# Key tiles added on VectorE ahead of the denominators' product, and the router's logits with operands swapped, in the attention stage of a decoder block

**Trace summary.** One profiled execution on the slowest core, in us unless ns is written; L12 is line 12 of the kernel. 1 busy time (PEld: TensorE's weight loads), 2 busy tenths in 40 slices (PEclk: granted clock), 3 DMA queues, 4 the chain that ended last, 5 costly groups with the idle time before them and its releaser, 6 DMA issues. The chain is left out here.

```text
span 2508.8 us, 48016 instructions
## 1 busy us (share of the span) xinstructions
PE 2397.1 (96%) x16966; PEld 2121.4 (85%) x16966; DVE 1495.2 (60%) x2609; ACT 1213.9 (48%) x1952; POOL 654.9 (26%) x1047
## 2 busy tenths in 40 slices
PE   6999999999998799999999993899999999999998
PEld 5999999999997688888888872688898888888887
DVE  6887887887886466666667676534333333334332
ACT  6665665665663445444444444244444443434442
POOL 3111111111113454545454521203031120303031
PEclk9999999999999899999999995999999999999999
DMA  4111111111114767676767642315242343414230
GB/s 135 42 37 44 51 35 45 50 35 45 50 38 141 195 169 205 163 192 175 187 180 189 177 114 97 113 68 136 77 113 80 101 119 95 113 68 119 80 90 21
DMA packets 237796, 262.29 MB, mean 105 GB/s; under 512 B 71258, under 2 KB 161370, under 8 KB 237521
## 3 DMA queue, kind: packets, MB, share of 16 engines
q1 hardware_dynamic: 196400, 237.48, 33.0%
q0 software_dynamic: 41120, 21.67, 4.6%
HBM read 183.73 MB, written 68.80 MB: 101 GB/s over the span
## 5 line engine op out<-in xcount | busy, mean ns | idle before, releaser
L2785 DVE TENSOR_TENSOR d_h_l<-d_hf,d_h_h 128x616 fp32r<-128x616 f32 x124 | 99.2, 800 | 389.7 <-ACT d_h_h L2592 389.7
L2490 PE MATMUL d_psH<-d_xgT_h,d_w_l 128*128 128x308 f32 x1024 | 314.7, 307 | 3.7 <-ACT d_hf L2647 2.3
L2647 ACT ACTIVATE d_hf<-d_psH,d_b1c 128x308 f32<-128x308 f32 x256 | 130.8, 518 | 386.0 <-PE d_psH L2492 385.1
L2491 PE MATMUL d_psH<-d_xgT_l,d_w_h 128*128 128x308 f32 x1024 | 311.5, 304 | 0.0
L2492 PE MATMUL d_psH<-d_xgT_h,d_w_h 128*128 128x308 f32 x1024 | 311.3, 304 | 0.0
L439 PE MATMUL a_psP<-s_xnT_h,s_w_l 128*128 128x256 f32 x1024 | 297.1, 290 | 7.5 <-ACT a_zs L691 2.7
L440 PE MATMUL a_psP<-s_xnT_l,s_w_h 128*128 128x256 f32 x1024 | 290.5, 284 | 0.0
L441 PE MATMUL a_psP<-s_xnT_h,s_w_h 128*128 128x256 f32 x1024 | 289.9, 283 | 0.0
L2443 POOL DMA_INDIRECT out_dram<-d_ob,d_to x35 | 91.7, 2620 | 597.0 <-ACT d_ob L2664 588.4
L2490 PE MATMUL d_psO<-d_w_h,d_h_l 128*123 128x512 f32 x620 | 244.2, 394 | 0.0
L2492 PE MATMUL d_psO<-d_w_h,d_h_h 128*123 128x512 f32 x620 | 244.0, 394 | 0.0
(11 more groups left out here) (479 smaller groups left out, 6145.5 us busy)
## 6 DMA issues: line engine op xcount, KB each, us to landing
d_w<-in_W_dram SPq DMA_DIRECT2D x64, 1024.0 KB, 6.1
b_qst<-qs_d SPq DMA_DIRECT2D x48, 512.0 KB, 6.9
b_kst<-ks_d SPq DMA_DIRECT2D x96, 256.0 KB, 4.2
s_raw<-in_x_dram SPq DMA_DIRECT2D x16, 512.0 KB, 3.5
s_xres<-in_x_dram SPq DMA_DIRECT2D x16, 512.0 KB, 3.6
x_d<-s_xres SPq DMA_DIRECT2D x16, 512.0 KB, 2.8
s_raw<-in_ctxT_dram SPq DMA_DIRECT2D x16, 512.0 KB, 6.6
b_xa<-x_d SPq DMA_DIRECT2D x16, 512.0 KB, 7.7
```

The lines of the kernel that those rows point to most:

```text
L2490: pe.matmul(out, lo_w, hi_x, start=first, stop=False)
L2491: pe.matmul(out, hi_w, lo_x, start=False, stop=False)
L2647: act.activation(hf[:, m % 2, n * HALF:(n + 1) * HALF], psH[n][:, 0:HALF], ACT.Silu, bias=b1c[par][:, m:m + 1]).then_inc(silu_s, 1)
L2785: dve.tensor_tensor(out, a, b_, ALU.subtract).then_inc(done, 1)
```

**Timings so far.**

- median of 3 runs: 2509.89 us (2509.68 to 2515.21)
- profiled execution, its own time: 2510.38 us
- its span: 2508.8 us
- PE, PEld busy: 2397.1 us (96%), 2121.4 us (85%)
- DVE, ACT, POOL busy: 1495.2 (60%), 1213.9 (48%), 654.9 us (26%)
- attention stage: about 840 to 1520 us of the span

**Computes.**

```python
def _L0_xattn_ref(q, v, k, Wq, bq, Wk, bk, Wv, bv, Wo, bo):
    ...
    scores = jnp.einsum('bhqd,bhkd->bhqk', qh, kh) / jnp.sqrt(jnp.asarray(DK, qh.dtype))
    probs = jax.nn.softmax(scores, axis=-1)
    ctx = jnp.einsum('bhqk,bhkd->bhqd', probs, vh)
    concat = ctx.transpose(0, 2, 1, 3).reshape(b, s, h)
    return concat @ Wo.T + bo

def _L0_ffn_ref(x_btd, Wr, br, W1, b1, W2, b2):
    ...
    probs = jax.nn.softmax(x @ Wr + br, axis=-1)      # 8 experts
    gates, ids = jax.lax.top_k(probs, K)
    ...

x = x + _L0_xattn_ref(_layernorm(x, axis=-1), ctx_1024, ctx_1024, ...)
x = x + _L0_ffn_ref(_layernorm(x, axis=-1), ...)
```

**Modification.** In `pv`, VectorE first adds the two key tiles of `PT` (`add_keys`, 128 x 1024), into the buffer `xn` or `xn3`, and `ones` is multiplied with the sum; in `ending` only groups 1 and 2 do so. In the router, `wr` padded to 32 columns is the stationary operand and `xn3T` moves, in four strips of partitions; VectorE copies this to SBUF, and a second product with `fold` adds the strips and turns them back. As `xn` also holds `xn3T`, ScalarE's copy into it waits for group 1's products. The store of `xn3` is issued earlier on the queue. `cf_s` counts three in place of two for each group.

```diff
-        sel = sb("sel", [P, G])
+        sel, fold = sb("sel", [P, G]), sb("fold", [P, NE])
+        rows_a, rows_b = (t[:].rearrange("p t d -> p (t d)").rearrange("p (g s) -> p g s", g=G) for t in (xn, xn3))
+        def summed(b, j):
+            return rows_a if j % 2 or second(b) and j == 0 else rows_b
+        def added(j):
+            return j in (1, 2)
...
                     for n in range(2):
                         store(ks_d, tk_st, KD, range(2 * n, 2 * n + 2))
+                        if prev2 and n == 0:
+                            sp.wait_ge(ln3, 7 * (b - 1))
+                            sp.dma_start(xn3_v[b - 2], xn3[:]).then_inc(xn3_st, 16)
...
                 def v_tile(t):
...
                     for kk in range(KD):
+                        if prev2 and t and kk == 1:
+                            fold_logits()
                         mm = split_mm(v_bank(b, t)[:], cx_h[:, kk, c], cx_l[:, kk, c], w_h[2][:, kk, :], w_l[2][:, kk, :],
                                       kk == 0, kk == KD - 1)
...
                 def pv(hb, j, v):
...
-                    for half_, w in enumerate((V[v], None)):
-                        for kt in range(TT):
-                            for h in range(G):
-                                c = slice((G * j + h) * DK, (G * j + h + 1) * DK)
-                                mm = pe.matmul(psV[h * DK:(h + 1) * DK, half_ * S:(half_ + 1) * S],
-                                               ones[:] if w is None else w[:, kt, c], PT[:, j % 2, h, kt, :],
-                                               start=kt == 0, stop=kt == TT - 1)
+                    for kt in range(TT):
+                        for h in range(G):
+                            c = slice((G * j + h) * DK, (G * j + h + 1) * DK)
+                            pe.matmul(psV[h * DK:(h + 1) * DK, 0:S], V[v][:, kt, c], PT[:, j % 2, h, kt, :],
+                                      start=kt == 0, stop=kt == TT - 1)
+                    pe.wait_ge(cf_s, 3 * (KD * hb + j) + 1)
+                    for h in range(G):
+                        mm = pe.matmul(psV[h * DK:(h + 1) * DK, S:2 * S], ones[:], summed(hb + 1, j)[:, h, :], start=True, stop=True)
                     mm.then_inc(pv_mm, 1)
...
                 def logits():
...
-                    for t in range(TT):
-                        for kk in range(KD):
-                            mm = pe.matmul(psV[:, t * NE:(t + 1) * NE], xn3T[:, kk, t * P:(t + 1) * P], wr[:, kk, :],
-                                           start=kk == 0, stop=kk == KD - 1)
+                    for kk in range(KD):
+                        mm = pe.matmul(psV[kk * DK:(kk + 1) * DK, 0:S], wr[:, kk, :], xn3T[:, kk, :], start=True, stop=True)
+                    mm.then_inc(r_mm, 1)
+
+                def fold_logits():
+                    pe.wait_ge(lg_s, 2 * (b - 2) + 1)
+                    for t in range(TT):
+                        mm = pe.matmul(psV[:, S + t * NE:S + (t + 1) * NE], xn3T[:, 0, t * P:(t + 1) * P], fold[:], start=True, stop=True)
                     mm.then_inc(r_mm, 1)
...
                 if prev2:                                  # ScalarE
                     act.wait_ge(r_tp, b - 1)
+                    if prev:
+                        act.wait_ge(pv_mm, KD * (b - 1) + 2)
                     copy(xn3T, psT[:], r_cp)
...
+                def add_keys(hb, j):                       # VectorE
+                    dve.wait_ge(exp_s, U * hb + 2 * j + 2)
+                    if j == 2 and prev2:
+                        dve.wait_ge(xn3_st, 16 * (b - 1))
+                    dve.tensor_tensor(summed(hb + 1, j), PT[:, j % 2, :, 0, :], PT[:, j % 2, :, 1, :], ALU.add).then_inc(cf_s, 1)
...
+                if prev2:
+                    add_keys(b - 2, KD - 1)
                 if prev:
                     row_max(0, 0)
...
                 if prev2:
                     x2(0)
+                if prev:
+                    add_keys(b - 1, 0)
+                if prev2:
                     x2(1)
...
                     ctx_lo(b - 1, 0)
+                    add_keys(b - 1, 1)
                     row_max(3, 0)
...
+                if prev2:
+                    dve.wait_ge(r_mm, 2 * (b - 2) + 1)
+                    dve.tensor_copy(xn3T[:, 0, :], psV[:, 0:S]).then_inc(lg_s, 1)
+                if prev:
+                    add_keys(b - 1, 2)
```

More of the change, by code:

```diff
@@ L71, in __init__ @@
         self.bqc, self.bkc, self.bvc = sb("bqc", [P, KD]), sb("bkc", [P, KD]), sb("bvc", [P, KD])
-        self.wr, self.brb = sb("wr", [P, KD, NE]), sb("brb", [P, NE])
+        self.wr, self.brb = sb("wr", [P, KD, 32]), sb("brb", [P, NE])
         self.w_ld, self.w_hi, self.w_lo = [sem(f"w_ld{i}") for i in range(2)], sem("w_hi"), sem("w_lo")
@@ L1055, in attention_phase @@
         MADE = 10
+        FOLD = MADE + 4 + KD
         ione, grows = sb("ione", [P, NE], I32), sh.raw[:, 4 * EARLY * NE:(4 * NE + 5) * EARLY]
@@ L1089, in attention_phase @@
         xnl = sh.raw[:].rearrange("p (t d) -> p t d", t=TT)
+        def added(j):
+            return j in (1, 2)
+        elg = PT[:, 0, 0, 0, :]
         def ctx_parts(hb):
@@ L1193, in body @@
                         next_context(b)
-                if prev2:
-                    sp.wait_ge(ln3, 7 * (b - 1))
-                    sp.dma_start(xn3_v[b - 2], xn3[:]).then_inc(xn3_st, 16)
             def ending():
@@ L1319, in ones_rows @@
                 g.tensor_copy(iof[:], ione[:]).then_inc(setup, 1)
+                g.memset(wr[:, :, NE:], 0.0).then_inc(setup, 1)
+                g.memset(fold[:], 0.0).then_inc(setup, 1)
+                for kk in range(KD):
+                    pool.wait_ge(setup, MADE + 4 + kk)
+                    g.affine_select(out=fold[:], in_=fold[:], compare_op=ALU.not_equal, fill=1.0, base=-DK * kk,
+                                    pattern=[[-1, NE]], channel_multiplier=1).then_inc(setup, 1)
             def ending():
@@ L1459, in pv @@
                     pe.wait_ge(exp_s, U * hb + 2 * j + 2)
-                    wait(pe, cf_s, 2 * (KD * hb + j))
+                    wait(pe, cf_s, 3 * (KD * hb + j))
                     if j == 0:
@@ L1464, in pv @@
                     if j == 2 and prev2:
-                        pe.wait_ge(lg_s, b - 1)
-                    for half_, w in enumerate((V[v], None)):
-                        for kt in range(TT):
-                            for h in range(G):
-                                c = slice((G * j + h) * DK, (G * j + h + 1) * DK)
-                                mm = pe.matmul(psV[h * DK:(h + 1) * DK, half_ * S:(half_ + 1) * S],
-                                               ones[:] if w is None else w[:, kt, c], PT[:, j % 2, h, kt, :],
-                                               start=kt == 0, stop=kt == TT - 1)
+                        pe.wait_ge(lg_s, 2 * (b - 1))
+                    for kt in range(TT):
[6 more added lines that the diff above has]
+                        mm = pe.matmul(psV[h * DK:(h + 1) * DK, S:2 * S], ones[:], summed(hb + 1, j)[:, h, :], start=True, stop=True)
                     mm.then_inc(pv_mm, 1)
@@ L1478, in out_proj @@
                     if t:
-                        pe.wait_ge(cf_s, 2 * KD * (b - 1))
+                        pe.wait_ge(cf_s, 3 * KD * (b - 1))
                     elif cur:
@@ L1505, in logits @@
                     if prev:
-                        pe.wait_ge(cf_s, 2 * (KD * (b - 1) + 2))
+                        pe.wait_ge(cf_s, 3 * (KD * (b - 1) + 2))
                     else:
                         pe.wait_ge(x2_s, 2 * (b - 1))
+                    if isinstance(b, int) and b == 2:
+                        pe.wait_ge(setup, FOLD)
+                    for kk in range(KD):
+                        mm = pe.matmul(psV[kk * DK:(kk + 1) * DK, 0:S], wr[:, kk, :], xn3T[:, kk, :], start=True, stop=True)
+                    mm.then_inc(r_mm, 1)
+                def fold_logits():
+                    pe.wait_ge(lg_s, 2 * (b - 2) + 1)
                     for t in range(TT):
-                        for kk in range(KD):
-                            mm = pe.matmul(psV[:, t * NE:(t + 1) * NE], xn3T[:, kk, t * P:(t + 1) * P], wr[:, kk, :],
-                                           start=kk == 0, stop=kk == KD - 1)
+                        mm = pe.matmul(psV[:, S + t * NE:S + (t + 1) * NE], xn3T[:, 0, t * P:(t + 1) * P], fold[:], start=True, stop=True)
                     mm.then_inc(r_mm, 1)
@@ L1634, in pv @@
                     pe.wait_ge(exp_s, U * hb + 2 * j + 2)
-                    pe.wait_ge(cf_s, 2 * (KD * hb + j))
+                    pe.wait_ge(cf_s, 3 * (KD * hb + j))
                     if j == 0:
                         pe.wait_ge(v_cp, 2 * B)
-                    for half_, w in enumerate((V[hb % 2], None)):
+                    for kt in range(TT):
+                        for h in range(G):
+                            c = slice((G * j + h) * DK, (G * j + h + 1) * DK)
```

(61 more changed lines are left out.)

**Outcome.** The kernel now needs 0.98% more time.

The kernel became slower. It takes 2536.36 us (median of 4 runs, 2533.2 to 2536.59) against 2510.9 us for the kernel before (the median with a fourth run beside the three above); the ratio is 1.0098, 95% interval 1.0086 to 1.011. The forecast was 2481 us.

The account below looks back on a forecast made before the run. TensorE, busy for all 559 us from 903 to 1462 us, was taken as the bound. From 2509.9 us, 38 us saved and 8 us of new waits gave 2480 us; the prediction was 2481 us, range 2472 to 2494.

Parts of the forecast that it names:

- Work taken off TensorE comes off the end, unless a wait takes its place: In the stage from 903 to 1462 us, TensorE is the bound, so its savings shorten the kernel: 38 us gross.
- the 28 us forecast for the denominators: In `pv`, the denominators' half shrinks to eight instructions, saving about 0.45 us in each of some 62 groups.
- the 10 us for the logits: In the router, logits of 1.70 us become strips and a fold product, saving 0.7 us in each of 14 batches.
- The size of the saving on TensorE: In `pv` about 0.45 us a group; in the router, strips 0.45 us and fold product 0.42 us for 1.70 us.
- VectorE should still keep up: Four adds and a copy in each batch raise VectorE's load from 28.8 to about 34 us of a 41 us batch.
- The new waits: Around group 1's add and product, then ScalarE's copy into `xn3T` and `max_rows(2)`: 0.6 us a batch, 8 us in all.
- The rival named in the prediction: All four adds between an exponential and a waiting TensorE: 4.9 us added against 2.5 saved, 2544 us; slower had chance 0.04.

**Why the prediction was wrong.**

**The main cause.** The change adds four 1.22 us additions a batch to VectorE, and new steps to the router, and what it takes off TensorE in exchange is worth nothing. Runs of parts show both. With the denominators' product halved on TensorE and nothing added elsewhere, the kernel took 2513.4 us against 2511.2. With the router's part alone it took 2516.7, 5.3 us slower. With both parts and the additions cut to one column it took 2520.2, and with their full length 2536.4: 16 of the 25 us are the length of the additions, and the other 9 stay although TensorE has less to do.

**"Work taken off TensorE comes off the end, unless a wait takes its place": this step failed, by all of the 28 us forecast for the denominators and the 10 us for the logits.** It was read from TensorE being busy for all of the 559 us from 903 to 1462 us. That says that TensorE never waited; it doesn't say that others had room. Three chains arrived just as TensorE did. One runs through the queue and ScalarE: the load of q, the store of a k tile behind it, ScalarE's seventh projection tile, a copy, the third group's maxima, then TensorE. Before, that tile started at 1197.93 us, 10.43 us after the load of q was issued, and TensorE's next product that needs the chain at 1200.58; ScalarE waited there for the store in every batch already (32.4 us in 13). With the product halved the tile started 10.4 to 11.8 us after the load; TensorE waited 7.1 us for it in 11 of 13 batches, 3.7 us more for the maxima behind it, and 3.4 us for the third tile of q, held in the same way by a store of q. The second is ScalarE's exponential and copy of V's first half ahead of V's second tile: 2.35 us from the product that starts it, where the logits' 1.70 us filled the gap without remainder. The third is GpSimd's, up to the first group's maxima: 0.2 us of room.

**Where a batch's time goes** can be read from the traces in three legs, from one issue of the load of q to the next, in the mean of 11 or 12 batches. The first ends when ScalarE starts the seventh projection tile, the second when it starts the first tile of the next batch, the third with the next load of q. The second leg follows TensorE's own list, apart from the waits named, but only one of the four halved products lies in it. In the third GpSimd sets the pace: from the first tile of q to the last it goes through its list for 12.5 us with 1.0 us of gaps, the same before and with the product halved.

| | first leg | second | third | batch |
|---|---|---|---|---|
| kernel before | 10.4 | 17.1 | 15.5 | 43.0 |
| denominators' product halved, nothing added | 11.0 | 16.8 | 15.5 | 43.2 |
| router's part alone | 10.8 | 17.5 | 15.5 | 43.7 |
| changed, additions of one column | 11.0 | 17.2 | 15.5 | 43.7 |
| changed, one-operand stand-ins of full length | 11.0 | 17.3 | 16.3 | 44.6 |
| changed kernel | 11.0 | 17.4 | 16.3 | 44.7 |

So the halved products gain 0.3 us in the second leg, of the 1.8 us taken off TensorE in a batch, and the first leg gives 0.6 us back. The router's part adds 0.4 us to the second leg. The additions' length adds 0.8 us to the third, in which GpSimd then needs 13.4 us for the same list.

**The size of the saving on TensorE** was right where it could be seen: 0.44 us a group for 0.45 forecast. The logits take 0.57 us and the product that adds their strips 0.36, near the 0.45 and 0.42 forecast. The terms were right and the kernel gained nothing by them.

**"VectorE should still keep up": failed.** The forecast put VectorE's load of 34 us beside a batch of 41 and read the difference as room. The load was sized well (the additions take 1.225 us, as forecast from the subtraction of that shape), but VectorE works in order, and the addition for the fourth group stands directly ahead of the first two row maxima of the next group of heads. Those come just in time for GpSimd and TensorE: TensorE waits 12.3 us in 13 batches there. With a stand-in of the same length that reads one operand the wait was 12.2 us and the kernel took 2533.1 us; with additions cut to one column, 0.6 us and 2520.2.

**The new waits** were put at 0.6 us a batch, for the second group's late addition and, behind its product, ScalarE's copy into the shared buffer and the third group's maxima. TensorE does wait at that place, 4.5 us in 12 batches, but 3.7 us of it come with the product halved and no addition or shared buffer at all, so that the reason given was hardly the one. Nor is it the largest: TensorE waits 35.9 us in about 12.5 batches, 2.9 us each. The copy's new wait for the second group's products wasn't tested alone.

**GpSimd stopped by VectorE** was not in the prediction. In the trace after, a GpSimd cast of 0.19 us takes 1.25 beside VectorE's addition of two SBUF tiles. The Trainium skill, "SBUF — State Buffer", section "SBUF: two separate sides", says that a VectorE instruction with two SBUF inputs and a GpSimd instruction that reads SBUF exclude each other for the whole instruction; the trace agrees. Yet it was hardly the cause: with one-operand stand-ins GpSimd ran at its old lengths and the kernel took 2533.1 us for 2536.4, a difference inside the spread. GpSimd had to wait for the late maxima anyway, and its stretch of 13.4 us stayed as long.

**The rival named in the prediction** (2544 us, all additions between an exponential and a waiting TensorE) was near in time, by luck. Its mechanism was not the one: no wait of TensorE stands ahead of the products that use the sums, and the additions delay what stands behind them in VectorE's list.

**Open.** That these legs hold a batch at 43 us once TensorE has less to do is read from the traces, not shown by a run. No run shortened the stretch from the load of q to the store of k, or GpSimd's list. Why the first leg grew from 10.4 to about 11 us is open too. It isn't the queue's volume as a whole: with the product halved and only a quarter of the context loaded, the kernel took 2515.2 us.

**What to carry to other kernels.**

An engine busy for the whole of a stretch may be one of several chains of equal length. Before a saving on it is counted, look at what the other engines hand over next to it: here several handovers ended within 0.1 to 0.2 us of their use, and the savings ahead of them were lost. Follow one batch from a transfer to the same transfer of the next, and count only the saving on that path. The cheapest test is to leave out the work without paying for it; here that run would have shown that nothing was to be gained. An instruction added to an engine with time to spare is priced by what stands right behind it in that engine's list, not by the engine's share of busy time.

**What the runs showed of the hardware.**

In the kernel with the halved product a store of 128 KB lands 1.7 to 1.8 us after its issue in the median for the stores of q, and 4.4 to 4.8 us for the stores of k, the first of which are issued behind 1.5 MB of loads on the same queue. Issuing that load behind the first stores of k, 14 to 15 us after the last store of q for 2 us before, made the kernel 90 us slower at the same bytes; TensorE's granted clock fell from 1.00 to 0.94 in that stretch, and what each of the two cost isn't separated. Four strips of 32 columns with 256 columns moving (eight instructions) take 0.54 to 0.57 us from start to start, against 0.89 to 0.98 for sixteen.
